# Two-step top-p attention, adjacency products and a 64-expert layer on one core: the first attention step in parts of five, five and one row tile, with the second step's first logits ahead of the last attention product

### What does this kernel compute?

```python
def top_p_attention(X, W1, W2, W3):              # 1354 rows
    logits = (X @ W1.T @ W2.T) @ (X @ W3.T).T    # 1354 x 1354
    probs = softmax(logits)
    # keep the largest entries of each row until their sum reaches 0.9
    A = probs * mask
    return A / A.sum(-1, keepdims=True)

R = S + eye(N); R = R / R.sum(-1, keepdims=True) # S: the adjacency
Xf = Xa = layernorm(x); Z = 0
for n in range(2):
    A = top_p_attention(Xa, W1, W2, W3)
    Xf, Xa = R @ Xf, A @ Xa
    Z = Z + Xf @ U1[n].T + Xa @ U2[n].T
x = x + layernorm(X0 + Z) * g + b                # X0 = layernorm of the input x
x = x + experts(layernorm(x))                    # router, the best 2 of 64, relu(x W1 + b1) W2 + b2
```

### What does the change do?

The first step's parts become five, five and one tile; the orders of the three engines' programs and of the claims of banks follow. One more tile's maxima stand ahead of the first search, and ScalarE takes the sixth tile's exponentials ahead of the copies of the `U1` products. Of the second step's inputs, the first two groups of four tiles are transposed and turned into queries between the first step's attention products, and ScalarE, no longer VectorE, copies those queries. The second step's logits of tiles 0 and 1 are made for the first two banks (columns 0 to 1023) ahead of the last attention product, and for the third bank after it; VectorE takes their maxima in that order. The last three tiles' transposes go one by one into a bank of the other pool.

```diff
@@ -33,7 +33,7 @@
-PARTS = (((0, 4), (4, 8), (8, T)), ((0, T),))
+PARTS = (((0, 5), (5, T - 1), (T - 1, T)), ((0, T),))
...
@@ -299,15 +303,19 @@
+        logit_order = [(0, i, c) for i in range(T) for c in range(NB)]
+        logit_order += [(1, i, c) for i in range(2) for c in range(2)] + [(1, 0, 2), (1, 1, 2)] + [(1, i, c) for i in range(2, T) for c in range(NB)]
+        logit_turn = {what: turn % (T * NB) for turn, what in enumerate(logit_order)}
...
         part_turn = {what: turn for turn, what in enumerate([what for what in out_order if what[0] == "au" or (what[0] in "ra" and what[1] == 1)])}
@@ -472,19 +480,29 @@
                     last = nc.tensor.transpose(ob[:, (i - a) * P:(i - a + 1) * P], src[:, i, 0:D], ident)
                 last.then_inc(s_tp[kind], 1)
 
+            def last_rows_transposed(i):
+                a, b = BANK_TILES[2]
+                if i == a:
+                    claim_out("ax", 2)
+                pe.wait_ge(s_ac, i + 1)
+                last = nc.tensor.transpose(out_of("ax", 2)[:, (i - a) * P:(i - a + 1) * P], a1[:, i, 0:D], ident)
+                if i + 1 == b:
+                    last.then_inc(s_tp["ax"], 1)
+
             def queries(n, c):
                 c0, w = wide[c]
                 pe.wait_ge(s_te[("x", "ax")[n]], c + 1)
-                ob = claim_set("q", n, c)
+                ob = claim_out("q", n, c) if ("q", n, c) in out_turn else claim_set("q", n, c)
                 nc.tensor.matmul(ob[:, 0:w], whole_mix, t_a[:, c0:c0 + w], start=True, stop=True).then_inc(s_q[n], 1)
 
-            def logits(n, i):
-                if i == 0:
-                    pe.wait_ge(s_te[("x", "ax")[n]], NB)
-                if i * P % BANK == 0:
+            def logits(n, i, banks=range(NB)):
+                if i * P % BANK == 0 or n == 1:
                     pe.wait_ge(s_qc[n], i * P // BANK + 1)
-                ob = claim_set("l", n, i)
-                for c0, w in chunks:
+                ob = claim_set("l", n, i) if 0 in banks else set_of("l", n, i)
+                for c in banks:
+                    c0, w = chunks[c]
+                    if i < 2:
+                        pe.wait_ge(s_te[("x", "ax")[n]], c + 1)
                     nc.tensor.matmul(ob[:, c0:c0 + w], t_q[:, i * P:(i + 1) * P], t_a[:, c0:c0 + w], start=True, stop=True).then_inc(s_lg[n], 1)
 
             def u1_products(i):
@@ -556,38 +574,47 @@
             count_opens(0, 0)
             logits(0, 7)
             kept_transposed(0, 0)
+            logits(0, 8)
             kept_transposed(0, 1)
             attention(0, 0)
+            logits(0, 9)
             kept_transposed(0, 2)
-            logits(0, 8)
             attention(0, 1)
-            count_opens(0, 1)
             kept_transposed(0, 3)
             attention(0, 2)
-            logits(0, 9)
+            kept_transposed(0, 4)
             attention(0, 3)
-            kept_transposed(0, 4)
             logits(0, 10)
+            count_opens(0, 1)
             attention(0, 4)
+            transposed(a1, "ax", 0)
             kept_transposed(0, 5)
             kept_transposed(0, 6)
             attention(0, 5)
-            transposed(a1, "ax", 0)
+            queries(1, 0)
+            kept_transposed(0, 7)
+            attention(0, 6)
+            kept_transposed(0, 8)
             count_opens(0, 2)
-            attention(0, 6)
-            for i in range(7, T):
-                kept_transposed(0, i)
-                if i > 7:
-                    attention(0, i - 1)
+            attention(0, 7)
+            kept_transposed(0, 9)
+            attention(0, 8)
             transposed(a1, "ax", 1)
-            attention(0, T - 1)
-            queries(1, 0)
+            kept_transposed(0, 10)
             queries(1, 1)
-            transposed(a1, "ax", 2)
+            attention(0, 9)
+            logits(1, 0, (0, 1))
+            logits(1, 1, (0, 1))
+            last_rows_transposed(8)
+            last_rows_transposed(9)
+            attention(0, 10)
+            last_rows_transposed(10)
+            logits(1, 0, (2,))
+            logits(1, 1, (2,))
             queries(1, 2)
 
-            logits(1, 0)
-            for i in range(1, T):
+            adj_product(0, 0)
+            for i in range(2, T):
                 logits(1, i)
                 adj_product(0, i - 1)
             adj_product(0, T - 1)
                 c0, w = wide[c]
                 act.wait_ge(s_tp[kind], c + 1)
-                nc.scalar.activation(t_a[:, c0:c0 + w], set_of(kind, c)[:, 0:w], ACT.Copy).then_inc(s_te[kind], 1)
+                nc.scalar.activation(t_a[:, c0:c0 + w], bank_of(kind, c)[:, 0:w], ACT.Copy).then_inc(s_te[kind], 1)
+
+            def second_query_copy(c):
+                c0, w = wide[c]
+                act.wait_ge(s_q[1], c + 1)
+                ob = out_of("q", 1, c) if c == 2 else set_of("q", 1, c)
+                nc.scalar.activation(t_q[:, c0:c0 + w], ob[:, 0:w], ACT.Copy).then_inc(s_qc[1], 1)
 
             def exps(n, i):
                 act.wait_ge(s_neg[n], i + 1)
...
             copy_bank("ax", 1)
-            attention_copy(0, T - 1)
+            kept_copy(0, 10)
+            second_query_copy(1)
+            attention_copy(0, 9)
+            attention_copy(0, 10)
             copy_bank("ax", 2)
-            for i in range(T):
+            exps(1, 0)
+            second_query_copy(2)
+            product_copy(0)
+            for i in range(1, T):
                 exps(1, i)
                 product_copy(i)
             for i in range(T):
@@ -1082,16 +1122,17 @@
                 with dve.If(any_flag(i) > 0):
                     exact_row(i, scan, above)
 
-            def maxima(n, i):
-                ob, k = set_of("l", n, i), 0
-                for bank, (c0, w) in enumerate(chunks):
-                    dve.wait_ge(s_lg[n], NB * i + bank + 1)
-                    parts = BANK_CHUNKS[n][bank]
+            def maxima(n, i, banks=range(NB)):
+                ob = set_of("l", n, i)
+                for bank in banks:
+                    c0, w = chunks[bank]
+                    dve.wait_ge(s_lg[n], logit_turn[n, i, bank] + 1)
+                    parts, k = BANK_CHUNKS[n][bank], sum(BANK_CHUNKS[n][:bank])
                     for c in range(parts):
-                        V.max(cand[:, i, 8 * k:8 * k + 8], ob[:, c0 + w * c // parts:c0 + w * (c + 1) // parts])
-                        k += 1
-                settle()
-                V.tensor_reduce(negmax[:, i:i + 1], cand[:, i, 0:8 * CHUNKS[n]:8], axis=AX.X, op=ALU.max, negate=True).then_inc(s_neg[n], 1)
+                        V.max(cand[:, i, 8 * (k + c):8 * (k + c) + 8], ob[:, c0 + w * c // parts:c0 + w * (c + 1) // parts])
+                if NB - 1 in banks:
+                    settle()
+                    V.tensor_reduce(negmax[:, i:i + 1], cand[:, i, 0:8 * CHUNKS[n]:8], axis=AX.X, op=ALU.max, negate=True).then_inc(s_neg[n], 1)
 
             def open_bracket(n, part):
                 bisect(0, part, 0)
@@ -1199,47 +1240,47 @@
                 pick_second(0, part)
                 find_cut(0, part)
 
-            for i in range(5):
+            for i in range(6):
                 maxima(0, i)
             search_first_step(0)
-            maxima(0, 5)
+            maxima(0, 6)
             read_opens(0, 0)
-            maxima(0, 6)
+            maxima(0, 7)
             settle_opens(0, 0)
             mask(0)
-            maxima(0, 7)
             mask(1)
             mask(2)
+            maxima(0, 8)
+            mask(3)
+            maxima(0, 9)
+            mask(4)
             search_first_step(1)
-            maxima(0, 8)
             read_opens(0, 1)
-            mask(3)
+            maxima(0, 10)
             settle_opens(0, 1)
-            mask(4)
-            maxima(0, 9)
-            mask(5)
-            mask(6)
-            maxima(0, 10)
+            for i in range(5, 9):
+                mask(i)
             search_first_step(2)
             read_opens(0, 2)
-            mask(7)
+            mask(9)
             settle_opens(0, 2)
-            for i in range(8, T):
-                mask(i)
+            mask(10)
             V.memset(hi[:, :], 2.0)
             V.memset(wins[1][:, :, 0:1], 0.0)
-            for c in range(NB):
-                query_copy(1, c)
 
             def row_sum(i):
                 m = rows(i)
                 dve.wait_ge(s_r[0], i + 1)
                 V.reciprocal(rinv[0:m, i:i + 1], out_of("r", 0, i)[0:m, D:D + 1]).then_inc(s_rinv, 1)
 
-            for i in range(T):
+            for i in range(2):
+                maxima(1, i, (0, 1))
+            for i in range(2):
+                maxima(1, i, (2,))
+            row_sum(0)
+            for i in range(2, T):
                 maxima(1, i)
-                if i >= 1:
-                    row_sum(i - 1)
+                row_sum(i - 1)
             open_bracket(1, 0)
             row_sum(T - 1)
             bisect(1, 0, 0)
```

(47 more changed lines are left out.)

### What did one profiled run look like?

How to read it: one execution, slowest core, us unless ns; L and a number is a source line. 1 busy time by engine, 2 the same in 40 slices (tenths; PEclk the granted TensorE clock), 3 DMA queues, 4 the chain that set the end, 5 groups by cost and what they waited for, 6 DMA issues and landing times. The chain is left out here.

```text
span 468.3 us, 7210 instructions
## 1 busy us (share of the span) xinstructions
PE 325.8 (70%) x2096; PEld 266.5 (57%) x2096; DVE 318.2 (68%) x1490; ACT 149.7 (32%) x352; POOL 115.5 (25%) x147
## 2 busy tenths in 40 slices
PE   2996589879899995997000499985333799999500
PEld 1443378779566773797000399963123499999400
DVE  5689686760899997999996999928741254554203
ACT  2364443624233444311000144543010055555300
POOL 1021000000000011522000005100377077777750
PEclk9998698989999998899555589985655899999955
DMA  8970000000000000000960000000014888710005
GB/s 282 414 316 22 1 1 3 1 3 1 1 2 1 2 1 1 2 1 25 411 253 1 2 0 2 2 8 1 18 52 139 199 276 276 260 66 21 19 17 179
DMA packets 15113, 38.42 MB, mean 82 GB/s; under 512 B 2947, under 2 KB 9718, under 8 KB 12628
## 3 DMA queue, kind: packets, MB, share of 16 engines
q1 hardware_dynamic: 11476, 31.44, 18.2%
q10 hardware_dynamic: 832, 3.56, 3.2%
q0 software_dynamic: 2752, 2.84, 2.1%
HBM read 31.06 MB, written 8.57 MB: 85 GB/s over the span
## 5 line engine op out<-in xcount | busy, mean ns | idle before, releaser
L1091 DVE MAX8 cand<-psum 128x8 f32<-128x26 f32 (+5 forms) x715 | 79.5, 191 | 4.8 <-PE psum L488 4.6
L488 PE MATMUL psum<-t_a,t_q 128*128 128x512 f32 x132 | 56.6, 572 | 8.5 <-ACT probs L713 8.2
L509 PEld LDWEIGHTS psum<-g,adj 128*128 128x128 f32 (+3 forms) x484 | 55.5, 188 | 1.9 <-issue 0.2
L509 PE MATMUL psum<-g,adj 128*128 128x129 f32 (+6 forms) x484 | 55.8, 275 | 0.0
L872 ACT ACTIVATE adj<-psum,probs 128x96 f32<-128x96 f32 x128 | 36.6, 336 | 52.2 <-PE psum L672 49.6
L753 ACT ACTIVATE p_t<-psum 128x1280 f32<-128x1280 f32 x22 | 27.2, 1236 | 72.6 <-PE psum L522 72.6
L522 PE MATMUL psum<-cs,probs 128*128 128x128 f32 (+1 forms) x242 | 36.1, 307 | 20.5 <-DVE probs L1185 10.6
L488 PEld LDWEIGHTS psum<-t_a,t_q 128*128 128x128 f32 x132 | 24.5, 196 | 35.3 <-issue 25.0
L522 PEld LDWEIGHTS psum<-cs,probs 128*128 128x128 f32 (+1 forms) x242 | 31.1, 157 | 22.7 <-DVE probs L1178 11.5
L404 POOL TENSOR_TENSOR g<-g,a 128x128 f32<-128x128 f32 x11 | 5.3, 479 | 142.6 <-ACT a L726 142.6
L713 ACT ACTIVATE probs<-psum,negmax 128x1354 f32<-128x1354 f32 x22 | 30.5, 1386 | 26.9 <-DVE negmax L1094 26.9
(11 more groups left out here) (194 smaller groups left out, 477.5 us busy)
## 6 DMA issues: line engine op xcount, KB each, us to landing
adj<-in_ew SPq DMA_DIRECT2D x14, 1024.0 KB, 6.4
adj<-in_adj_t SPq DMA_DIRECT2D x1, 6770.0 KB
slot_x<-p_t SPq DMA_DIRECT2D x1, 3168.0 KB, 32.1
probs<-slot_x ACTq DMA_DIRECT2D x4, 792.0 KB, 9.1
p_t<-in_ew SPq DMA_DIRECT2D x2, 1024.0 KB, 5.0
g<-token_y SPq DMA_DIRECT2D x2, 512.0 KB, 4.5
g<-in_x SPq DMA_DIRECT2D x1, 704.0 KB, 4.8
a<-in_x SPq DMA_DIRECT2D x2, 256.0 KB, 4.3
```

What stands on the lines that cost most here:

```text
L488: nc.tensor.matmul(ob[:, c0:c0 + w], t_q[:, i * P:(i + 1) * P], t_a[:, c0:c0 + w], start=True, stop=True).then_inc(s_lg[n], 1)
L509: last = nc.tensor.matmul(ob[0:m, 0:D + 1 - n], adj[0:rows(c), c, i * P:i * P + m], v[0:rows(c), c, :], start=(c == 0), stop=(c == T - 1))
L1091: V.max(cand[:, i, 8 * k:8 * k + 8], ob[:, c0 + w * c // parts:c0 + w * (c + 1) // parts])
```

### How long did it take before?

| what | value |
|---|---|
| time, median of 3 runs | 468.51 us (468.11 to 470.15) |
| the profiled execution: its own time | 470.08 us |
| its span in the trace | 468.3 us |
| TensorE matmul busy | 325.8 us (70%) |
| VectorE busy | 318.2 us (68%) |
| ScalarE busy | 149.7 us (32%) |
| GpSimd busy | 115.5 us (25%) |
| mean granted TensorE clock | 0.838 of full speed |

### What happened to the run time?

The kernel now needs 1.1% less time.

The changed kernel takes 463.29 us (462.62 to 465.44, 4 runs) where the kernel before takes 468.94 us (468.11 to 470.15, 4 runs) in the same runs: a ratio of 0.9892, with a 95% interval of 0.9867 to 0.9917 (the two medians alone give 0.9880). By the medians it is 5.65 us faster; 8 us had been forecast, and 463.29 lies inside the range of 457.5 to 464.5.

A forecast was written before the change was run, and what follows sets the result against it. VectorE's maxima were taken to bound the second step, so an earlier start moves the end about equally: first logits 9 to 11 us earlier, less 2 us given back, about 8 us, giving 460.5 us, between 457.5 and 464.5 us.

The forecast's parts named there:

- three things named as moving off the path: Before the second step's first maxima: fewer tiles left at the last mask, query copies to ScalarE, four of six logit banks early.
- Fewer tiles after the last mask: On TensorE at the first step's end: a part of one tile left when the last mask comes, instead of three.
- The query copies: Ahead of the second step's maxima: copying queries moves from VectorE to ScalarE, off the path; no separate size given.
- the four and five that the forecast counted: TensorE's work in VectorE's 13.57 us gap before the change: four transposes and five attention products, one after the other.
- the time of the first logits: Start of the second step on TensorE: mask at about 87 us plus about 23 us, logits at 110 to 112 us.
- The forecast's way to the other side: One-tile part's waits inside TensorE's list delay last mask, first logits from 119 us, total 469 us or more; slower: chance 0.03.
- What is given back: After the four early banks: waits for the third bank and the third tile's logits, taken off the gain as 2 us.
- three pieces that it was to be made of: Fewer tiles at the last mask, ScalarE's query copies and early logits, together 9 to 11 us before 2 us off.

### Why the direction was right and the size was too large

**The main cause: four banks of the second step's logits, made ahead of the last attention product.** That VectorE's maxima bound the second step, and that what brings them forward brings the end forward, held: the third tile's maxima started 5.16 us earlier, the second step's search 4.99 us, and the kernel became 5.65 us faster (463.29 against 468.94). With all the second step's logits put back behind the last product, and the rest of the change in place, it took 467.0 us. With the old parts of four, four and three tiles it took 464.56 us with the early banks and 467.93 without them. So the early banks are worth 3.4 to 3.7 us by the medians, and 2.4 to 3.6 us by the ratios to the kernel before: about half to three quarters of the gain. In the traces of both pairs they are worth 2.55 us between the end of the tenth attention product and the third tile's maxima, 13.08 us against 15.63 and 15.64. What the medians show beyond that isn't explained. In the profiled executions with late logits the tenth product also came about 2 us later, but that was ahead of anything this edit touches, and both were slower than the median of their kernel.

**The reason for it** is that VectorE used to wait 13.57 us for the second step while TensorE finished the last tiles. Now it has about 7.5 us of maxima from the early banks to do while TensorE transposes the last rows and does the last product, although that product starts 3.2 us later than before (117.04 against 113.83 us).

**Two of the three things named as moving off the path carry little.** Fewer tiles after the last mask, through parts of five, five and one: with the old parts back and the early logits kept, the kernel took 464.56 us, a ratio of 0.9898 to before where the changed kernel has 0.9892. The traces show why: TensorE doesn't wait for the last mask. With the new parts it waits 5.57 us for the sixth tile's mask and then works 23.85 us without a gap until the tenth product is done, at 113.39 us. With the old parts its last wait is for the ninth tile's mask, until 101.43 us, and it works 12.32 us, until 113.75. In the kernel before, too, that was the last wait, and two transposes and four products (one of them begun) were left when the last mask ended, not the four and five that the forecast counted:

```profile
100.71 2.17 PE L522 MATMUL psum<-cs,probs 128*128 128x128 f32 x11 [2.28 <-DVE probs L1178]
```

The query copies: with VectorE copying the queries again it took 463.07 us, no slower. In that trace the copies fall into times when VectorE waits anyway.

**The step that failed is the time of the first logits.** The forecast had the first mask of the second part of the tiles at 87 us, 23 us of TensorE's work from there, the first logits at 110 to 112 us, and so a start 9 to 11 us earlier. Measured: that mask started at 87.90 us, TensorE could begin on its tile only when it had ended, at 89.54 us, worked 23.85 us, and began the logits at 113.39 us; VectorE's maxima came 6.64 us earlier. So TensorE's start was put 2.5 us too early: 0.9 us because the mask came later, and 1.6 us because the mask's own time wasn't counted. The sum had a slip besides. It held TensorE's first logits against VectorE's first maxima of the kernel before (121.09 us), which come about 1 us behind the logits; TensorE's logits began at 120.03 us there, and 110 to 112 us would have been 8 to 10 us earlier.

Ahead of the second part's masks VectorE waits for the count of rows that need a second try (TensorE sums it), and again at the place where the program reads the count back into a register. These are its rows in the timeline of the changed kernel (L1198 copies the count, L1214 follows the read-back, L1219 is the mask):

```profile
80.92 0.15 DVE L1198 CAST opens_i<-psum 1x5 int32<-1x5 f32 x1 [1.17 <-PE psum L534]
...
87.55 0.17 DVE L1214 SCALAR_TENSOR_TENSOR kept<-zsum,kept 128x5 f32<-128x5 f32 x1 [3.56 <-issue]
...
87.90 6.21 DVE L1219 SCALAR_TENSOR_TENSOR probs<-probs,cut 128x1354 f32<-128x1354 f32 x4
...
102.33 0.14 DVE L1198 CAST opens_i<-psum 1x1 int32<-1x1 f32 x1 [3.66 <-PE psum L534]
```

Among the old second part's masks the wait at the read-back was 1.85 us; here it is 3.56. The forecast's way to the other side was that the waits on the one-tile part move the last mask back, so that the first logits come no sooner than 119 us. That wait came, 3.66 us, and the last mask ended at 106.4 us instead of 103.7; but TensorE, at work without a gap, didn't wait for it.

**The forecast had no term for the clock, which cost less.** TensorE stood idle for 5.57 us ahead of the sixth tile. From 89.54 to 93.83 us the granted clock was 0.56 of full speed, mostly the lower of its two levels, 1.2 and 2.4 GHz, and two tiles' transposes took 4.45 us. With seven products put into the idle time, whose results are never read, the clock was 1.00 and they took 2.96 us. So 1.5 of the 23.85 us are the clock's, where 23 had been forecast:

```profile
89.54:93.83 4.29, 4.29 (x23) 4.26 (x23) 4.29 (x3) 1.40 (x2) 0.00 (x0) 0.56 0.00 0
```

```profile
90.42:93.33 2.91, 2.79 (x23) 2.32 (x23) 2.91 (x2) 1.40 (x2) 0.00 (x0) 1.00 0.00 0
```

(Each a stretch: its ends, its length, busy time of TensorE, weight loads, VectorE, ScalarE and GpSimd, the granted clock, DMA; the upper of the changed kernel, the lower with the products.) By the Trainium skill, "TensorE: Matmul & The Clock Gate", Part 1, the throttled clock is the default, and activity releases it; the two stretches agree. The kernel with the added products took 463.01 us, which doesn't resolve the difference.

**What is given back** by the wait for the third tile's logits was put at 2 us and is 1.5 us: of 6.64 us at the first maxima 5.16 are left at the third tile, where VectorE waits 0.39 us for the adjacency product and 0.69 us for that tile's logits.

What stays open: moving the query products and transposes forward, without the early logits and with the old parts, gave 1.0 us (467.93), and the new parts 0.9 to 1.3 us; neither is told safely from nothing. The time lies in the forecast's range, but two of the three pieces that it was to be made of aren't seen in it.

### What carries over to other kernels?

Where one engine waits at the seam of two stages, look for work of the next stage that doesn't need the last piece of this one, and put it ahead of that piece; here four of six banks of logits needed only eight of eleven tiles, and made the largest part of the gain. A smaller last part of a staged search doesn't shorten the rest if the engine behind it isn't waiting for that part: look for the last gap in that engine's rows, and add up the work behind it. When sizing such a shift, start the sum where the awaited instruction ends and not where it starts, compare the same engine's starts before and after, and take the wait of each read-back and the clock after each long wait from the rows.

### What was not expected of the hardware?

**One addition on GpSimd holds up a mask on VectorE.** Of the second step's masks (1.62 us each) one is longer by 1 to 2.6 us in every trace. The timeline of the kernel before:

```profile
281.35 2.96 POOL L427 TENSOR_TENSOR g<-g,bs 128x1408 f32<-128x1408 f32 x1
281.51 4.22 DVE L1185 SCALAR_TENSOR_TENSOR probs<-t_a,cut,probs 128x1354 f32<-128x1354 f32 x1
```

and of the changed kernel:

```profile
276.31 1.65 DVE L1226 SCALAR_TENSOR_TENSOR probs<-t_a,cut,probs 128x1354 f32<-128x1354 f32 x1
276.49 4.28 POOL L435 TENSOR_TENSOR g<-g,bs 128x1408 f32<-128x1408 f32 x1
...
279.61 2.60 DVE L1226 SCALAR_TENSOR_TENSOR probs<-t_f,cut,probs 128x1354 f32<-128x1354 f32 x1
```

Where the addition starts first, it takes 2.96 us and the mask 4.22; where the mask is first by 0.18 us, it takes 1.65, the addition 4.28, and the next mask 2.60. In the five other traces the addition starts 0.5 to 1.2 us ahead of a mask, and that mask takes 3.24 to 3.89 us. In all six traces where the addition is first, the mask ends 1.4 us after the addition does, as if it had been held until then. The mask path loses 2.60 us before and 1.0 after: 1.6 of the 7.5 us between the two profiled spans. The Trainium skill, "GPSIMD Engine Reference", section 1 (Specifications), has the two engines share their SBUF interfaces, with contention for VectorE instructions that have two SBUF inputs; these masks have two, and the rows agree. That the order of the starts decides is read from these traces and wasn't tried by itself.

**The clock falls after the same wait in one execution and not in another.** Two of the kernels tried have the old parts, one with the early logits and one without; TensorE's program is the same in both up to the tenth attention product. Waiting for the last part's search, TensorE stood 1.63 us ahead of the count of rows for a second try and of the seventh attention product in the first, and 1.64 us in the second. That product then took 2.72 us in the first, at a granted clock of 1.00, and 4.35 us in the second, at 0.59. A difference of 1.6 us between traces of these kernels may be no more than that.
